# Shift, norm and feed-forward of six layers as one stage, with the norm's gain in the first weights and its shift in the first bias

## The diff under test

Shift, norm and feed-forward become one stage, `feed_forward`, with no barrier inside. The shifted copy `XS` goes. Centring is done by two accumulating matmuls per chunk with a constant `centre` (identity minus 1/128, upper 64 rows in the first, lower 64 in the second), the second on tokens 0 to 254 of each sequence into columns 1 to 255; ScalarE squares out of PSUM, and VectorE copies the centred chunk to SBUF. GpSimd multiplies the gain into a copy `W1` of the first weights, and six one-column matmuls of the first weights with the norm's shift give a term that VectorE adds to the first bias. ScalarE's pass with gain and shift goes. The loop over pairs of chunks is written out, with the work of neighbouring chunks interleaved in each engine's stream. `var`, `root`, `spread_root`, `spread_diag` and `gate` compute what they computed in `layer_norm` and `geglu`.

```diff
@@ -1643,7 +1643,7 @@
 
 def first_weights(nc, C, L):
 
-    def body(loaded):
+    def body(loaded, cleared, made):
         with nc.Block() as block:
             @block.sync
             def _(sp):
@@ -1651,7 +1651,15 @@
                 sp.dma_start(L.win[:, :, :, :], C.c["window"]).then_inc(loaded, 16)
                 load_attention(sp, C, L, 0, loaded)
                 sp.wait_ge(loaded, 16 * (2 + ATTENTION_LOADS))
-    run_stage(nc, ["loaded"], body)
+
+            @block.vector
+            def _(dve):
+                nc.vector.memset(L.centre[:, :, :], 0.0).then_inc(cleared, 1)
+                dve.wait_ge(cleared, 1)
+                for k in range(2):
+                    rows = slice(64 * k, 64 * k + 64)
+                    nc.vector.tensor_tensor(L.centre[rows, k, :], C.ident[rows, :], C.mean_w[rows, :], ALU.subtract).then_inc(made, 1)
+    run_stage(nc, ["loaded", "cleared", "made"], body)
 
 
-def shift_tokens(nc, C, L):
-
-    def body(shifted):
-        with nc.Block() as block:
-            @block.vector
-            def _(dve):
-                v = lambda t: t[64:P, :].rearrange("p (b s) -> p b s", b=B)
-                nc.vector.memset(v(L.XS)[:, :, 0:1], 0.0)
-                nc.vector.tensor_copy(L.XS[0:64, :], C.XT[0:64, :])
-                nc.vector.tensor_copy(v(L.XS)[:, :, 1:S], v(C.XT)[:, :, 0:S - 1]).then_inc(shifted, 1)
-    run_stage(nc, ["shifted"], body)
-
-def geglu(nc, C, L, layer_after):
-
-    def body(loaded, a_ready, g_ready, gelu_ready, h_ready, y_ready, added):
+def feed_forward(nc, C, L, layer_after):
+
+    TPB = CH // P
+    HB = TPB // 2
+    NT2 = NT // 2
+
+    def body(loaded, xc_full, centred, squared, var_ready, offset, logs, y_ready, y_squared, v_scaled, halved, stepped, root_ready, spread_d, spread_a, root_spread, scaled, w_scaled, b_full, b_moved, g_ready, a_ready, gelu_ready, h_ready, o_full, added):
         with ExitStack() as s:
             sb = sbuf(nc, s)
+            xc, sq, diag = (sb(n, [P, NCH, CH]) for n in ("xc", "sq", "diag"))
+            ve, ln, y, t, r = (sb(n, [P, NT]) for n in ("ve", "ln", "y", "t", "r"))
             ge = sb("ge", [P, 2, CH])
             hb = sb("hbg", [P, 2, 3, CH])
+            W1 = sb("W1g", [P, 2 * FI])
+            b1 = sb("b1s", [P, 2, 3])
             block = s.enter_context(nc.Block())
-            jobs = [(q, t) for q in range(2) for t in range(3)]
+            cols = lambda c: slice(c * CH, (c + 1) * CH)
+            half = lambda h: slice(h * NT2, (h + 1) * NT2)
+            variance = lambda h: C.ps[6 + h][:, 0:NT2]
+            spread = lambda c: C.ps[(6, 5, 7, 6)[c]]
...
+                def centre(c):
+                    two = lambda x: x.rearrange("p (b s) -> p b s", b=CH // S)
+                    nc.tensor.matmul(C.ps[c][:, :], L.centre[:, 0, :], C.XT[:, cols(c)], start=True, stop=False, skip_group_check=True)
+                    nc.tensor.matmul(two(C.ps[c])[:, :, 1:S], L.centre[:, 1, :], two(C.XT[:, cols(c)])[:, :, 0:S - 1], start=False, stop=True, skip_group_check=True).then_inc(xc_full, 1)
...
+                def up(q, t):
+                    i0, n = FIT[t]
+                    j = 3 * q + t
+                    if j == 0:
+                        pe.wait_ge(centred, NCH)
+                        pe.wait_ge(w_scaled, 1)
+                    if t == 0:
+                        pe.wait_ge(scaled, q + 1)
+                    if j >= 2:
+                        pe.wait_ge(h_ready, j - 1)
+                    nc.tensor.matmul(C.ps[j % 2][0:n, :], W1[:, FI + i0:FI + i0 + n], C.HT[:, cols(q)], start=True, stop=True).then_inc(g_ready, 1)
+                    nc.tensor.matmul(C.ps[2 + j % 2][0:n, :], W1[:, i0:i0 + n], C.HT[:, cols(q)], start=True, stop=True).then_inc(a_ready, 1)
+
+                def down(q):
+                    if q >= 2:
+                        pe.wait_ge(added, q - 1)
+                    for t, (i0, n) in enumerate(FIT):
+                        pe.wait_ge(h_ready, 3 * q + t + 1)
+                        mm = nc.tensor.matmul(C.ps[4 + q % 2][:, :], L.W2[0:n, t, :], hb[0:n, q % 2, t, :], start=(t == 0), stop=(t == 2))
+                    mm.then_inc(o_full, 1)
+
+                def bias():
+                    for a in range(2):
                         for t, (i0, n) in enumerate(FIT):
+                            k = 3 * a + t
+                            mm = nc.tensor.matmul(C.ps[4][0:n, k:k + 1], L.W1[:, a * FI + i0:a * FI + i0 + n], L.cols[:, 2:3], start=True, stop=True, skip_group_check=True)
+                    mm.then_inc(b_full, 1)
+
+                centre(0)
+                centre(1)
+                var(0)
+                var(1)
+                centre(2)
+                centre(3)
+                bias()
+                spread_root(0)
+                spread_root(1)
+                var(2)
+                var(3)
+                up(0, 0)
+                up(0, 1)
+                spread_root(2)
+                up(0, 2)
+                up(1, 0)
+                spread_root(3)
+                up(1, 1)
+                down(0)
+                up(1, 2)
+                up(2, 0)
+                up(2, 1)
+                down(1)
+                up(2, 2)
+                up(3, 0)
+                up(3, 1)
+                down(2)
+                up(3, 2)
+                down(3)
...
+                def keep(c):
+                    dve.wait_ge(squared, c + 1)
+                    nc.vector.tensor_copy(xc[:, c, :], C.ps[c][:, :]).then_inc(centred, 1)
...
+                def scale(c):
+                    dve.wait_ge(centred, c + 1)
+                    dve.wait_ge(root_spread, c + 1)
+                    nc.vector.tensor_tensor(C.HT[:, cols(c)], xc[:, c, :], spread(c)[:, :], ALU.mult).then_inc(scaled, 1)
...
+                def residual(q):
+                    dve.wait_ge(o_full, q + 1)
+                    x = C.XT[:, cols(q)]
+                    nc.vector.scalar_tensor_tensor(x, C.ps[4 + q % 2][:, :], L.cols[:, 0:1], x, ALU.add, ALU.add).then_inc(added, 1)
+
+                keep(0)
+                add_eps(0)
+                keep(1)
+                root(0)
+                keep(2)
+                keep(3)
+                scale(0)
+                dve.wait_ge(b_full, 1)
+                last = FIT[2][1]
+                full = C.ps[4][:, 0:6].rearrange("p (a t) -> p a t", a=2)
+                nc.vector.tensor_tensor(b1[:, :, 0:2], L.b1[:, :, 0:2], full[:, :, 0:2], ALU.add).then_inc(b_moved, 1)
+                nc.vector.tensor_tensor(b1[0:last, :, 2:3], L.b1[0:last, :, 2:3], full[0:last, :, 2:3], ALU.add).then_inc(b_moved, 1)
+                add_eps(1)
+                scale(1)
+                root(1)
+                gate(0, 0)
+                scale(2)
+                gate(0, 1)
+                gate(0, 2)
+                scale(3)
+                gate(1, 0)
+                gate(1, 1)
+                residual(0)
+                gate(1, 2)
+                gate(2, 0)
+                gate(2, 1)
+                residual(1)
+                gate(2, 2)
+                gate(3, 0)
+                gate(3, 1)
+                residual(2)
+                gate(3, 2)
+                residual(3)
+
+            @block.gpsimd
+            def _(pool):
+                nc.gpsimd.tensor_scalar(W1[:, :], L.W1[:, :], L.cols[:, 1:2], None, ALU.mult).then_inc(w_scaled, 1)
...
+                def square(c):
+                    act.wait_ge(xc_full, c + 1)
+                    nc.scalar.activation(sq[:, c, :], C.ps[c][:, :], ACT.Square).then_inc(squared, 1)
...
+                def gelu(q, t):
+                    n = FIT[t][1]
+                    j = 3 * q + t
+                    act.wait_ge(g_ready, j + 1)
+                    if j == 0:
+                        act.wait_ge(b_moved, 2)
+                    nc.scalar.activation(ge[0:n, j % 2, :], C.ps[j % 2][0:n, :], ACT.Gelu, bias=b1[0:n, 1, t:t + 1]).then_inc(gelu_ready, 1)
+
+                square(0)
+                square(1)
+                root(0)
+                square(2)
+                spread_diag(0)
+                spread_diag(1)
+                square(3)
+                root(1)
+                spread_diag(2)
+                spread_diag(3)
+                gelu(0, 0)
+                gelu(0, 1)
+                gelu(0, 2)
+                gelu(1, 0)
+                gelu(1, 1)
+                gelu(1, 2)
+                for q in range(2, NCH):
+                    for t in range(3):
+                        gelu(q, t)
...
-        L.XS = sb("XS", [P, TOK])
+        L.centre = sb("centre", [P, 2, P])
...
             local_attention(nc, C, L, layer)
-            shift_tokens(nc, C, L)
-            layer_norm(nc, C, C.HT, gain=L.cols[:, 1:2], shift=L.cols[:, 2:3], src=L.XS)
-            geglu(nc, C, L, layer_after)
+            feed_forward(nc, C, L, layer_after)
```

More of the change, by code:

```diff
@@ L2147, in _ @@
             def _(pe):
[L2148 to L2156, removed]
-                        for t, (i0, n) in enumerate(FIT):
```

(83 more changed lines are left out.)

## The computation

```python
def shift_tokens(t):
    a, s = jnp.split(t, 2, -1)
    s = jnp.pad(s, ((0, 0), (1, 0), (0, 0)))[:, :-1]
    return jnp.concatenate([a, s], -1)

def ffn_layer(x, g, bln, W1, b1, W2, b2):
    mu = x.mean(-1, keepdims=True)
    var = ((x - mu) ** 2).mean(-1, keepdims=True)
    xn = (x - mu) / jnp.sqrt(var + 1e-05) * g + bln
    hg = xn @ W1 + b1
    a, gate = jnp.split(hg, 2, -1)
    return a * jax.nn.gelu(gate, approximate=False) @ W2 + b2
for i in range(DEPTH):   # 6
    x = attn_layer(shift_tokens(x), Wqkv[i], q_scale[i], k_scale[i], Wo[i]) + x
    x = ffn_layer(shift_tokens(x), ln_g[i], ln_b[i], W1[i], b1[i], W2[i], b2[i]) + x
```

## Where the time went without the edit

| | |
|---|---|
| median of three runs | 4304.17 us (4302.78 to 4307.29) |
| the profiled execution's own time | 4307.23 us |
| its span in the profile | 4305.3 us |
| granted TensorE clock, mean | 0.878 of full |
| TensorE matmul (PE) busy | 3508.9 us, 82% |
| VectorE (DVE) busy | 2785.1 us, 65% |
| ScalarE (ACT) busy | 2200.4 us, 51% |
| GpSimd (POOL) busy | 1365.9 us, 32% |

### Its profile

How to read it: one execution, slowest core, us unless ns; L and a number is a source line. 1 busy time by engine, 2 the same in 40 slices (tenths; PEclk the granted TensorE clock), 3 DMA queues, 4 the chain that set the end, 5 groups by cost and what they waited for, 6 DMA issues and landing times. The chain is left out here.

```text
span 4305.3 us, 70557 instructions
## 1 busy us (share of the span) xinstructions
PE 3508.9 (82%) x23314; PEld 2213.5 (51%) x23314; DVE 2785.1 (65%) x8756; ACT 2200.4 (51%) x5112; POOL 1365.9 (32%) x1044
## 2 busy tenths in 40 slices
PE   4834962586998899889989997999799967966888
PEld 3711331233776477557746774677477623433455
DVE  4665658565886688578848884877588645545533
ACT  1022421244886588568847873887488622323321
POOL 1210000003663466156606651664256300000000
PEclk6856975687998999999999998999899977976889
DMA  0004200321000000000010000000000004103100
GB/s 21 1 5 84 28 6 2 67 25 32 5 4 16 17 4 5 23 9 5 4 28 5 4 5 28 4 5 4 27 5 4 4 35 46 17 7 78 19 26 10
DMA packets 132936, 77.76 MB, mean 18 GB/s; under 512 B 56010, under 2 KB 124632, under 8 KB 132572
## 3 DMA queue, kind: packets, MB, share of 16 engines
q1 hardware_dynamic: 132572, 73.21, 8.7%
HBM read 52.35 MB, written 13.64 MB: 15 GB/s over the span
## 5 line engine op out<-in xcount | busy, mean ns | idle before, releaser
L1767 PE MATMUL psum<-Wqkv,xs 128*128 128x512 f32 x1152 | 629.7, 635 | 86.0 <-DVE xs L1882 54.0
L1990 POOL TENSOR_TENSOR t<-qk,TB 128x512 f32<-128x512 f32 x384 | 571.2, 1509 | 57.3 <-ACT sqk L2017 57.3
L1940 DVE CUSTOM_DVE_ANT_0 sml<-psum,win,nrq 128x160 f32<-128x160 f32 (+1 forms) x1536 | 471.6, 362 | 177.2 <-PE psum L1791 174.2
L2069 ACT ACTIVATE el<-sml,nml 128x160 f32<-128x160 f32 (+1 forms) x1536 | 510.0, 408 | 49.9 <-DVE nml L1940 48.3
L1995 POOL TENSOR_TENSOR t<-t,t 128x1024 f32<-128x1024 f32 x192 | 458.2, 2387 | 15.1
L1195 ACT ACTIVATE PT<-psum 128x1024 f32<-128x1024 f32 (+1 forms) x256 | 245.6, 969 | 404.3 <-PE psum L1038 221.1
L1998 POOL TENSOR_TENSOR t<-t,rt 128x512 f32<-128x512 f32 x192 | 204.0, 1063 | 654.7 <-DVE rt L1905 654.2
L1813 PEld LDWEIGHTS psum<-VV,pO 128*128 128x128 f32 x3072 | 379.2, 192 | 59.3 <-issue 37.3
L1813 PE MATMUL psum<-VV,pO 128*128 128x65 f32 x3072 | 389.1, 270 | 8.5 <-ACT pO L2084 6.1
L1001 PE MATMUL psum<-KS,QS 48*128 48x256 bf16 (+2 forms) x1024 | 195.9, 308 | 188.1 <-DMA KS<-qk_parts 94.2
L1791 PE MATMUL psum<-kTl,qTl 64*128 64x160 f32 (+1 forms) x3072 | 293.7, 310 | 0.0
(11 more groups left out here) (488 smaller groups left out, 6622.8 us busy)
## 6 DMA issues: line engine op xcount, KB each, us to landing
qk_parts<-parts SPq DMA_DIRECT2D x24, 512.0 KB, 2.6
QS<-qk_parts SPq DMA_DIRECT2D x384, 32.0 KB
KS<-qk_parts SPq DMA_DIRECT2D x384, 32.0 KB
Wqkv<-in_L_ffn_Wqkv_dram SPq DMA_DIRECT2D x18, 512.0 KB, 4.9
VP<-VV SPq DMA_DIRECT2D x192, 32.5 KB, 1.9
Wo<-in_L_ffn_Wo_dram SPq DMA_DIRECT2D x6, 512.0 KB, 6.1
mi<-in_mask_Bx1xSxS_ik_dram SPq DMA_DIRECT2D x1, 2048.0 KB, 8.7
WV<-in_L_ffn_expert_wv_dram SPq DMA_DIRECT2D x4, 512.0 KB
```

The source lines that it names most:

```text
L1767: nc.tensor.matmul(F[:, :], xs[:, u // 2 % 2, u % 2 * P:(u % 2 + 1) * P], Wqkv[:, w:w + CH], start=True, stop=True).then_inc(p_full, 1)
L1940: last = nc.vector.tensor_tensor_reduce(sm[:, c % 2, k, 0:W], SC[c % 2][:, hh, x * W:(x + 1) * W], win[:, u % 2, 0, KW - W:KW], nrq8[:, u ...
L1990: nc.gpsimd.tensor_tensor(t2[:, :, H, d * H2:(d + 1) * H2], qk[:, :, H, (1 - d) * H2:(2 - d) * H2], TB[:, u % 2, :, d * H2:(d + 1) * H2].u ...
L2069: last = nc.scalar.activation(e[:, c % 2, k, KW - W:KW], sm[:, c % 2, k, 0:W], ACT.Exp, scale=-1.0, bias=nm[:, c % 2, k:k + 1])
```

## Measured

The kernel now needs 1.1% less time.

The kernel after takes 4253.33 us (median of 4 runs, 4248.77 to 4259.72) against 4303.48 us for the kernel before, measured beside it (4297.34 to 4307.29, 4 runs). The ratio is 0.9886, 95% interval 0.9868 to 0.9903: about 50 us less.

What follows compares the result with a forecast made beforehand. TensorE was taken to bound the stretch: 46.5 us of work plus 4, 0.8, 2.5 and 1.3 us gave 55 us against 59.7 us, about 5 us saved a layer, 30 us in all: 4273 us, range 4250 to 4292 us.

Steps and rivals of the forecast that it cites:

- TensorE bounds the stretch after the change: Between two attention stages, TensorE sets the time: 48 matmuls 41.5 us, variances 3.6 us, bias 1.4 us, 46.5 us in all.
- 0.87 us for a matmul: On TensorE at the higher clock, a matmul of two passes takes 0.87 us, taken from 12 passes in 5.32 us.
- 4 us for the low clock at the start: At the start of each layer's stretch, 4 us added because the first matmuls still run at the low clock.
- 2.5 us for the root, the table change and the first Gelu: In each stretch, 2.5 us added while the second half's root and ScalarE's table change hold up the first Gelu.
- 0.8 us at the start and 1.3 us of tail: At the two ends of each layer's stretch, 0.8 us added at the start and 1.3 us of tail.
- The way to the other side: Stalls on VectorE's interleaved work keep TensorE at low clock through first up-projections: 8 us more a layer, about 4320 us.
- GpSimd's product and the centring constant off the path: The product on GpSimd and the making of the centring constant lie off the path; no time was added for them.
- the stretch of before: Old code between two attention stages: 59.7 us a layer, 22.9 us of them before the first up-projection.

## Afterwards

### Why the prediction was right in direction and short in size

Forecast were 4273 us with a range of 4250 to 4292 us; measured were 4253.33 us. The direction and the mechanism hold, the saving was 50 us where 30 us were forecast, and the measured time lies only 3 us above the range's lower end.

**Main cause of the measured outcome.** The stretch between two attention stages shrank from 347.6 to 301.9 us over the six layers, 7.6 us each. A half to two thirds of it comes from putting norm and feed-forward in one stage with the engines' work interleaved, the rest from the arithmetic: with the shift inside the centring, gain and shift folded into weights and bias, and both stages, their barrier and the old order kept, the six stretches took 332.4 us, 15.2 us less than before and 30.5 us more than after. How the low clock fell in single layers is in these sums; the shortest stretches of the three kernels are 57.0, 53.4 and 49.7 us, which makes the shares even, and by the whole kernel's time the arithmetic gives 0.44% of the 1.14%, about two fifths. The merging with the old arithmetic kept was not run. The largest piece of the merging that was found is the second half of the norm under the first up-projections: with the whole norm put ahead of them the one stage took 319.0 us, 17.1 us more, by a longer wait (2.64 us against 1.51 us) and 3.4 us at half clock behind it in the stretch looked at. The feed-forward's old order put back in the one stage cost 7.0 us. The 6.4 us that are left of the merging, the barrier and the order inside the norm, were not taken apart, and pieces taken back one at a time need not add up.

**TensorE bounds the stretch after the change: right.** It was forecast with 46.5 us of work at the upper clock. Start to start, the 48 full-width matmuls take 41.1 us (96 passes of 0.428 us), the variances 3.5 us and the bias 1.1 us, together 45.7 us, in a stretch of 49.7 us. The forecast's 0.87 us for a matmul does not come out of the row it named, 12 passes in 5.32 us, which gives 0.89 us; from start to start a matmul took 0.857 us.

**4 us for the low clock at the start: the step that failed.** The sum took it for granted in every layer. Two layers out of six lost 1.6 to 1.9 us to it, four nothing at all: 0.6 us a layer on average where 4 us were put in. Which level a stretch starts at is handed over by the attention stage, and that differs between executions of the same attention code: four of the six stretches started low in the kernel before, two in the kernel after, and none to three in the six kernels of the experiments. What the change removes is the pause: before, TensorE stood still for 4.1 us around the shift, and even in the two layers whose attention ended at the upper level the clock fell within 0.2 us of its first matmul; after, the pause is 0.9 us, the clock stays where it is, and where it was low it rose 4.2 and 4.7 us into the stretch, against 7.7 to 8.6 us before.

The forecast put no later falls into the new stretch, and there are none. Before, with 32 one-column variance records in a row and waits at the norm's end, the granted clock fell up to three times a stretch, and the mean of the first stretch was 0.84. A part of what the clock is worth was measured in the old kernel, with matmuls of a tile that nobody reads put in TensorE's waits: the unchanged feed-forward took 33.8 us instead of 35.2 to 36.8 us, while the norm, in which the clock still fell, did not get shorter.

TensorE was at two levels only, 0.50 and 1.00; a pass took 0.85 us from start to start at the one and 0.43 us at the other. The Trainium skill says the same in "TensorE: Matmul & The Clock Gate", Part 1, "What's actually happening": the clock gate is binary, 1.2 or 2.4 GHz. The trace agrees.

**2.5 us for the root, the table change and the first Gelu: too large.** The wait measured is 1.51 us, at the third up-projection. ScalarE's table load took 1.28 us, and the first Gelu began 0.01 us behind its end, 1.31 us behind the end of the instruction ahead of the load. The Trainium skill, "ScalarE: Activation LUTs", section "What ACT_TABLE_LOAD costs", gives about 1283 ns for the load, which this trace confirms, and some 1380 ns of drain with it; here the Gelu followed at once, and the measurement decides.

**0.8 us at the start and 1.3 us of tail: right.** Measured are 0.9 us to the first matmul and 1.0 us from the last pass's end, at 0.43 us a pass, to the end of the residual.

**The way to the other side (a long in-order stream that stalls and keeps the clock low):** it did not happen. Behind the first matmul one wait of over 1 us is left, at the third up-projection, and the clock stays up through it. With the whole norm put ahead of the first up-projection the one stage does show such a place: a wait of 2.64 us and, from 0.8 us behind it, 3.4 us at half clock.

**GpSimd's product and the centring constant off the path: right.** The product of gain and first weights takes 2.0 us at the stretch's start, and ends 11 us before the first up-projection wants it. The constant is made once, ahead of the first layer, and VectorE then waits 12.1 us for the attention stage.

Weighing the terms in a layer at the upper clock: 55.1 us were forecast and 49.7 us measured. 4 us of the difference are the clock term, 1.0 us the Gelu term, 0.8 us the size of the work, and small restarts of under 1 us in all go the other way. Over the six layers the clock term was put in at 24 us and measured at 3.5 us (1.86 and 1.63 us in two layers), the largest miss. A smaller one went against it: the stretch of before was taken as 59.7 us from the first layer, the longest of the six, where their mean is 57.9 us, 11 us in all. With the mean in its place the same sum would have said about 4287 us, 34 us off; that the measured time lies inside the range is in part owed to these two errors going opposite ways.

### What to carry to other kernels

Where TensorE bounds a stage and the two stages around a barrier leave it waiting for small serial work (roots, table changes, tails of a pass), put them in one stage and lay independent full-width matmuls over that work: here 2.7 us a layer hung on where two spreading matmuls stood. Count the granted clock as a part of the order of work, and not as a fixed cost of each start: read it with the windows view on either side of each wait, and price what the new order does to each drop. Folding a scale into weights or a shift into a matmul paid little by itself here, where the result still waited at a barrier: 1.5 and 1.7 us a layer, and 2.5 us for both, against 7.6 us with the stages merged.

### What was not expected of the hardware

The granted clock can fall while TensorE is never idle. Two runs show it. In the old kernel with fillers it went from 1.00 to 0.50 about 3 us into 32 one-column matmul records in a row, which took 4.16 us without a wait inside (the last wait, of 0.63 us, had ended 6.4 us ahead of the fall); with both parts of the arithmetic changed and nothing merged it fell behind the 32 such records and the 12 of the bias, after 12.05 us in which TensorE was busy throughout. Split into two groups of 16 with 512-column matmuls around them, in the kernel after, the clock stayed at 1.00 in every layer once it was up. That the one-column records bring the fall is what these runs suggest; no run moved them alone. The busy column does not tell of it (6.30 us of 6.30 us busy ahead of the drop with the fillers, in a trace whose matmul ends are modelled); only the granted clock does.
